# A graph network on one core: how many groups of rows the gathers may run ahead of the sums

## The edit

Before a group of gathers GpSimd waits until sums of earlier groups are done. Before: for group g, those of groups up to g-4, the ones whose places in the ring are written anew. After: in the two layers' stages, those of groups up to g-2; the attention's stage (layer 2) keeps its wait. The `steps` are two for a group in the layers (two pairs of chunks). The ring keeps its 16 places.

```diff
             def gather(layer, o, table, ring, used, steps):
                 for g in range(GROUPS):
 
-                    at_least(pool, used, steps * (g - 3))
+                    at_least(pool, used, steps * (g - (3 if layer == 2 else 1)))
                     for u in range(4):
                         s = ring_slot(g, u)
                         c = 4 * g + u
```

## The program it belongs to

```python
def _rgcn_conv(x, W, Wroot, b, src, dst, etype):
    xs = x[src]
    seg = dst * R + etype
    sums = jax.ops.segment_sum(xs, seg, num_segments=N * R)
    cnt = jax.ops.segment_sum(jnp.ones_like(xs[:, 0]), seg, num_segments=N * R)
    mean = (sums / jnp.maximum(cnt, 1.0)[:, None]).reshape(N, R, -1)
    return x @ Wroot + b + jnp.einsum('nrd,rde->ne', mean, W)

h = jnp.maximum(_layernorm(x), 0.0)
h = jax.nn.relu(_rgcn_conv(h, W1, Wroot1, b1, src, dst, etype))
x = x + _rgcn_conv(h, W2, Wroot2, b2, src, dst, etype)
h = jnp.maximum(_layernorm(x), 0.0)
# attention: xw = h @ W; e = exp(leaky_relu(el[src] + er[dst])), normalised by its sum over each src
# x + elu(segment_sum(w * xw[dst], src) + b), for each head
```

## Where the time went without the edit

| | |
|---|---|
| median of the runs | 2029.0 us |
| profiled execution, its own time | 2029.35 us |
| its span | 2027.5 us |
| PE busy | 1680.3 us (83%) |
| DVE busy | 1546.7 us (76%) |
| POOL busy | 1422.8 us (70%) |
| ACT busy | 876.7 us (43%) |
| mean granted TensorE clock | 0.922 |

### One profiled run, no edit

One profiled execution on the slowest core, in us unless ns is written; L12 is line 12 of the kernel. 1 busy time (PEld: TensorE's weight loads), 2 busy tenths in 40 slices (PEclk: granted clock), 3 DMA queues, 4 the chain that ended last, 5 costly groups with the idle time before them and its releaser, 6 DMA issues.

```text
span 2027.5 us, 32786 instructions
## 1 busy us (share of the span) xinstructions
PE 1680.3 (83%) x7565; PEld 1067.3 (53%) x7565; DVE 1546.7 (76%) x4809; ACT 876.7 (43%) x2363; POOL 1422.8 (70%) x1421
## 2 busy tenths in 40 slices
PE   5879999689989989897777777777768888888886
PEld 2446555455555555553444444444446665665664
DVE  8999976766657766755888888888847777777776
ACT  2322476444435544453555555555523223223322
POOL 0267778577777777774777777777667777777774
PEclk9989999799989999999999999999967778878687
DMA  6323223145555555553333333333311111111111
GB/s 195 125 64 90 80 54 100 49 135 158 156 141 159 153 146 151 151 154 104 105 107 107 106 107 106 107 106 107 96 24 34 36 34 34 36 34 34 36 33 26
DMA packets 104151, 191.61 MB, mean 95 GB/s; under 512 B 33441, under 2 KB 45058, under 8 KB 103986
## 3 DMA queue, kind: packets, MB, share of 16 engines
q0 software_dynamic: 58432, 124.09, 24.7%
q1 hardware_dynamic: 45554, 65.61, 9.1%
HBM read 132.63 MB, written 56.79 MB: 93 GB/s over the span
## 4 chain that ended last, share of the span: by engine, by line
POOL 34%; PE 26%; issue 14%; DVE 10%; DMA 9%; DVEq 1%; ACT 1%; POOLq 0%; ACTq 0%; SPq 0%
POOL rows L384 20%; POOL cols L384 14%; PE bank L416 8%; PE bank L525 6%; DMA rows<-y_rows,dst_idx 6%; PE turn L450 3%; PE turn L452 3%; DMA cols<-attention_rows,src_idx 3%; DVE acc L1058 2%; PE bank L442 2%; DVE xb L1058 1%; DVE cols L948 1%; PE turn L416 1%; DVE cols L1191 1%; PE bank L410 1%
## 5 line engine op out<-in xcount | busy, mean ns | idle before, releaser
L384 POOL DMA_INDIRECT rows<-y_rows,dst_idx x832 | 807.1, 970 | 287.3 <-issue 226.5
L525 PE MATMUL bank<-rows,hot 128*128 128x256 f32 x1664 | 493.2, 410 | 180.3 <-DMA rows<-y_rows,dst_idx 122.1
L384 POOL DMA_INDIRECT cols<-attention_rows,src_idx x416 | 399.0, 959 | 142.9 <-issue 119.5
L525 PEld LDWEIGHTS bank<-rows,hot 128*128 128x128 f32 x1664 | 281.0, 192 | 385.0 <-DMA rows<-y_rows,dst_idx 131.1
L1058 DVE TENSOR_TENSOR acc<-bank,acc 128x256 f32 (+1 forms) x832 | 351.7, 423 | 87.4 <-issue 31.9
L627 PE MATMUL bank<-cols,hot 128*128 128x260 f32 x832 | 321.6, 523 | 82.0 <-DVE acc L1058 81.7
L416 PE MATMUL bank<-w_sb,hT 128*128 128x512 f32 x700 | 333.9, 607 | 0.6 <-ACT hT L724 0.5
L627 PEld LDWEIGHTS bank<-cols,hot 128*128 128x128 f32 x832 | 186.1, 250 | 175.4 <-issue 119.5
L371 POOL DMA_INDIRECT slots<-scatter_list x160 | 199.7, 1248 | 104.2 <-issue 104.2
L678 ACT ACTIVATE cols<-cols,src_hi 125x128 f16<-125x128 f16 x416 | 154.5, 562 | 181.7 <-DVE cols L945 181.7
L450 PE MATMUL turn<-cols 125*128 125x416 f16 x656 | 223.9, 341 | 8.7 <-ACT cols L678 8.6
(11 more groups left out here) (190 smaller groups left out, 2035.2 us busy)
## 6 DMA issues: line engine op xcount, KB each, us to landing
y_rows<-ystage SPq DMA_DIRECT2D x200, 256.0 KB
rows<-y_rows,dst_idx POOLq DMA_INDIRECT x832, 2.8
cols<-attention_rows,src_idx POOLq DMA_INDIRECT x416, 2.4
w_sb<-in_L_gnn_W SPq DMA_DIRECT2D x4, 1024.0 KB, 10.2
out<-rows SPq DMA_DIRECT2D x24, 128.0 KB
slots<-scatter_list POOLq DMA_INDIRECT x160
xb<-in_x SPq DMA_DIRECT2D x1, 2432.0 KB
attention_rows<-tabst SPq DMA_DIRECT2D x25, 34.0 KB, 2.2
```

Source lines behind the costliest of these rows:

```text
L384: pool.indirect_dma_start(out=ring[:, s, :], out_offset=None, in_=table, in_offset=bass.IndirectOffsetOnAxis(ap=o.idx[:, c:c + 1], axis=0) ...
L525: last = pe.matmul(sum_ps[p % 3][:, v * D:(v + 1) * D], hot[:, s, :], rows[:, s, :], start=True, stop=True)
```

## A guess before measuring

The prediction took GpSimd's row gathers, issued without a pause, to set the stage's end. 2029.0 us plus a 7.25 us stall and some 1 us for smaller misses gave 2037 us, 2033 to 2045 eight times in ten.

## Measured

Change in run time: +0.53%.

The change makes the kernel slower: 2040.73 us (median of 5 runs, 2040.26 to 2042.42) against 2030.2 us for the kernel before, run beside it. The ratio is 1.0053, 95% interval 1.0042 to 1.0064: 10.5 us lost by the medians, 10.8 (8.5 to 13.0) by the ratio. The profiled execution took 2042.42 us, its span is 2040.6 us.

What follows compares the result with a forecast made beforehand.

Steps and rivals of the forecast that it cites:

- The main cause, one stall of GpSimd while VectorE ranks the tiles for the second order: First layer, around 600 us: GpSimd would stall about 7.25 us before group 42 until 41 groups are summed, at 601.96 us.
- That the stall is not made up: First layer's end: the last sums wait for GpSimd's last gather, so the 7.25 us stall comes out there, delaying the second layer.
- The way to the other side: First layer, 750 to 900 us: TensorE may set the pace, slack eating the stall; 2029 to 2031 us (within 0.2%: chance 0.12).
- That the wait is met nearly everywhere else: Both layers' gather stages: except around 600 us the new wait is met, if by little, and asks nothing new of layer two.
- Some 1 us for smaller misses: Places where the sums lag the gathers by just one group: smaller misses of the new wait, some 1 us added.

## Review

### Why the prediction was right

The forecast was 2037 us (2033 to 2045), slower with a chance of 0.85. Measured are 2040.73 us, 10.5 over the kernel before, ratio 1.0053 (1.0042 to 1.0064); forecast was a loss of 8. Of the 3.7 us between the two times 1.2 is the kernel before itself, 2030.2 us in this comparison and 2029.0 when the forecast was made. A group is four gathers, fetched by GpSimd and summed by TensorE and VectorE. The new wait lets GpSimd begin a group when the sums two groups back are done, the old one when those four groups back are.

**The main cause, one stall of GpSimd while VectorE ranks the tiles for the second order: right.** Near 590 us VectorE is away from the sums, TensorE's next sum waits 6.97 us for it, and with only two groups allowed ahead GpSimd waits 6.77 and then 1.26 us before two groups of gathers, 7.4 us more than its usual 0.30. Forecast were 7.25, as one wait before the second of these groups; most of it came one group earlier. The forecast put VectorE's absence down to the ranking alone: of the 12 us in which it adds no sum, 4.6 are ranking, 4.62 a wait for TensorE's counts ahead of it, the rest other work. With the new wait before these two groups alone, and the old one everywhere else, the kernel lost 6.3 us (4.3 to 8.5). With the new wait everywhere but around the ranking it lost 2.2 (0.4 to 4.1).

**That the stall is not made up: right.** The idea was that GpSimd issues gathers without a pause and the stage ends with its last one, so that what it loses arrives at the end. The last gather of the first layer began 11.3 us later, and the second layer's last gather 11.3 later. The way to the other side, that TensorE sets the pace from 750 to 900 us and its slack eats the stall, is answered by the run with the new wait before those two groups alone: no gather after them waited for a sum, its last gather of the first layer still began 5.5 us late, and the time stayed up by 6.3 us. With the whole change it is TensorE that waits for rows, 15.4 us in the first layer instead of 4.5.

**That the wait is met nearly everywhere else: right.** Of 204 groups with the new wait, 4 waited visibly. Part of this is the stall's own work: in the kernel before, 52.75 groups were gathered and 51 summed as late as 650 us, 1.75 apart; after the stall it is 50.75 and 50, 0.75 apart. In the second layer the sums follow the gathers by less than a group (71.75 against 71 at 1300 us, before); the new wait there alone gave a ratio of 1.0001 (0.9991 to 1.0010).

**"Some 1 us for smaller misses": too small, and the term that was off.** The two further waits, 0.93 us before group 2 (the first sums come late) and 0.87 before group 93, make 1.8 us. That they reach the end, as the large one does, was argued and not shown: with the old wait kept around the ranking, and these two waits there, the kernel lost 2.2 us (0.4 to 4.1), but in its profiled execution the first layer's last gather began no later than before's (914.69 against 914.71 us). The 416 gathers of the first layer took 1.8 us more as well, 411.35 against 409.56, which the forecast had not. That this belongs to the change was not shown: in four other executions, with the new wait in fewer places or for three groups, the same 416 gathers took 407.8 to 409.3 us, the one with the same stall 407.8.

What stays open: by the ratios the parts run alone lose 6.3 and 2.2 us, the whole 10.8 (8.5 to 13.0); the sum of the parts is within the intervals, and whether the 2 us between are the longer gathers was not tried.

### What to carry to other kernels

A run-ahead is worth what it covers when the consumer stops, not what it is used for on average. Here the sums trail the gathers by about a group in most of the stage, which says that two groups are enough; the one place where they fall nearly three groups back says that they are not. Count issued and consumed items at the worst moment, and compare when the producer begins a group with when the consumer frees what the new rule asks for: that difference is how long the producer will stand. On the engine that sets the pace the loss comes near it: 9.23 us of standing lost 10.5 us here, 7.4 us lost 6.3 (4.3 to 8.5), and 2.45 us, with three groups, 1.0 (-0.8 to 2.8).

The Trainium skill, "Trainium Kernel Development and Optimization", section Best Practices, advises to double-buffer so that transfers and compute overlap. Two groups are that, and the second layer agrees (ratio 1.0001); the ranking in the first layer is where this case needs more than two.

### What the runs showed of the hardware

TensorE's own clock lengthens the pause. The windows view of the kernel after (PE busy with its instructions first, granted clock in the column PEclk):

```profile
585.00:589.00 4.00, 3.50 (x17) 2.38 (x15) 1.12 (x6) 1.25 (x4) 3.08 (x4) 1.00 0.59 179
589.00:595.00 6.00, 0.00 (x0) 0.00 (x0) 5.07 (x13) 0.00 (x0) 1.74 (x2) 0.69 0.23 60
595.00:604.00 9.00, 7.28 (x31) 5.43 (x31) 5.85 (x13) 2.05 (x6) 4.01 (x5) 0.50 0.21 60
607.00:620.00 13.00, 12.32 (x63) 7.83 (x62) 9.31 (x22) 6.97 (x19) 10.10 (x10) 1.00 0.64 156
```

From 589 to 595 us no matmul begins, and the granted clock falls (0.69 over these 6 us). Then it is 0.50, the lower of the two levels (1.2 GHz), until about 604 us: eight sum instructions take 3.78 us at 599.84 and 1.89 us at 606.24, and four take 2.08 us at 595.47 and 1.11 at 587.39. The kernel before has the same fall (0.50 from 593.5 to 602 us), and GpSimd, four groups ahead, did not wait there. So both of GpSimd's waits end with sums at half speed. At full speed the first would be some 1 us shorter and the second, 0.96 us over the usual, would be gone: an estimate from these rows, 2 of the 7.4 us; no run kept the clock up. The Trainium skill, "TensorE: Matmul & The Clock Gate", Part 1, states that an idle array falls to 1.2 GHz; the trace agrees with 0.50.

The longest gathers on GpSimd begin beside long VectorE instructions. The timeline of the kernel after:

```profile
383.04 3.48 DVE L1047 TENSOR_TENSOR cols<-iota,et_f 128x3200 f16<-128x3200 f16 x1
383.91 3.44 POOL L384 DMA_INDIRECT rows<-y_rows,dst_idx  x1 [0.30 <-issue]
...
589.42 0.81 DVE L874 TENSOR_TENSOR lists<-key 125x625 f32<-125x625 f32 x1
589.49 1.56 POOL L384 DMA_INDIRECT rows<-y_rows,dst_idx  x1 [0.30 <-issue]
590.27 0.81 DVE L876 TENSOR_TENSOR lists<-lists,nch 125x625 f32<-125x625 f32 x1
```

The gather beside the first took 3.44 us and the one beside the other two 1.56, where the median is 0.95. In the six traces of this case 74 gathers of the first layer took over 1.3 us; each began while VectorE was at one of the lines 874, 909, 913 and 1047. Not every gather that begins there is longer: of the 22 that begin beside line 909 in the kernel after, the shortest took 0.94 us and the longest 1.71. The Trainium skill, "SBUF — State Buffer", section Who interferes with whom, states that a VectorE instruction with two SBUF inputs contends with a GpSimd one that reads SBUF; the lines shown fit it, if a gather, which takes its row numbers from SBUF, counts as such a reader. No run took the VectorE work away.
